# Moving node and query evictions from ScalarE to VectorE and POOL in a macaron block

## The diff under test

The node eviction (bias added to the product of a stage) moves from ScalarE to VectorE. The query eviction on ScalarE, which wrote bf16 part 0, is dropped; VectorE writes the whole biased query in float32 to `q_left`, where it used to write the query less part 0. POOL then makes part 0 from `q_left`, subtracts it in place, and makes parts 1 and 2 as before. The first query of each block (i = 0) is left as it was. The counter of POOL's own steps is renamed, as both users share it.

```diff
@@ scalar @@
-                elif kind == "node":
-                    act.wait_ge(node_product, i + 1)
-                    act.activation(nodes[:, i // R + 1, cols(i)], work, ACT.Identity, bias=bias(i // R, F_NODE_BIAS))\
-                        .then_inc(node_ready, 1)
-                elif kind == "q":
-                    act.wait_ge(q_product, i + 1)
-
-                    wait(act, q_placed[i % R], PLACE * (i // R))
-                    act.activation(q_parts[i % R][:, 0, :], q_product_bank(i), ACT.Identity, bias=bias(i // R, F_Q_BIAS))\
-                        .then_inc(q_first, 1)
@@ vector @@
                 elif kind == "q":
-                    dve.wait_ge(q_first, i + 1)
+                    dve.wait_ge(q_product, i + 1)
                     wait(dve, q_third, i - R + 1)
-                    dve.scalar_tensor_tensor(out=q_left[i % R][:, :], in0=q_product_bank(i), scalar=bias(i // R, F_Q_BIAS),
-                                             in1=q_parts[i % R][:, 0, :], op0=ALU.add, op1=ALU.subtract)\
+                    dve.tensor_scalar(q_left[i % R][:, :], q_product_bank(i), bias(i // R, F_Q_BIAS), None, ALU.add)\
                         .then_inc(q_rest, 1)
...
+                elif kind == "node":
+                    dve.wait_ge(node_product, i + 1)
+                    dve.tensor_scalar(nodes[:, i // R + 1, cols(i)], work, bias(i // R, F_NODE_BIAS), None, ALU.add)\
+                        .then_inc(node_ready, 1)
@@ gpsimd @@
+            steps = itertools.count(1)
...
                 pool.tensor_tensor(out=parts[:, 0, :], in0=m, in1=sh.zero[:, 0:2], op=ALU.add)\
-                    .then_inc(neg_step, 1)
-                pool.wait_ge(neg_step, n + 1)
+                    .then_inc(pool_step, 1)
+                pool.wait_ge(pool_step, next(steps))
...
                 pool.wait_ge(rest, i + 1)
+                if kind == "q" and i > 0:
+                    wait(pool, q_placed[i % R], PLACE * (i // R))
+                    pool.tensor_tensor(out=parts[:, 0, :], in0=left[:, :], in1=sh.zero[:, 0:n], op=ALU.add)\
+                        .then_inc(q_first, 1)
+                    pool.wait_ge(q_first, i + 1)
+                    pool.tensor_tensor(out=left[:, :], in0=left[:, :], in1=parts[:, 0, :], op=ALU.subtract)\
+                        .then_inc(pool_step, 1)
+                    pool.wait_ge(pool_step, next(steps))
                 pool.tensor_tensor(out=parts[:, 1, :], in0=left[:, :], in1=sh.zero[:, 0:n], op=ALU.add)\
                     .then_inc(second, 1)
```

More of the change, by code:

```diff
@@ L8 @@
+import itertools
 from contextlib import ExitStack
@@ L357, in ffn @@
         scores_ready, max_done = sem("scores_ready"), sem("max_done")
-        neg_step, neg_split, neg_turned, neg_placed = sem("neg_step"), sem("neg_split"), sem("neg_turned"), sem("neg_placed")
+        pool_step, neg_split, neg_turned, neg_placed = sem("pool_step"), sem("neg_split"), sem("neg_turned"), sem("neg_placed")
         shifted_ready, exp_done, mix_done, mixed_ready = (
```

## What the kernel has to compute

```
x = x + 0.5 * ffn(layernorm(x))
x = x + attention(layernorm(x))      # 16 heads of 64, rotary, causal
x = x + 0.5 * ffn(layernorm(x))
```

```
for c in range(6):
    nsrc = min(c + 1, 5); snode = c - nsrc
    q = ew[c,0] * (nodes[c-1] @ We[eq] + be[eq])
    k = ew[c,1] * (nodes[snode] @ We[ek] + be[ek])
    v = ew[c,2] * (nodes[snode + nsrc//2] @ We[ev] + be[ev])
    o = mha(q, k, v, Wq[c], Wk[c], Wv[c], Wo[c])
    nodes[c] = act_w[c] * o + q
out = layernorm(nodes[5]) * g + b
```

## Where the time went without the edit

| what | value |
|---|---|
| median of 3 runs | 616.85 us |
| lowest and highest run | 608.07 and 655.77 us |
| profiled execution, slowest core | 613.3 us |
| span of the other cores in it | 604.0 to 610.0 us |
| TensorE (PE) busy | 557.8 us, 91% |
| ScalarE (ACT) busy | 451.3 us, 74% |
| VectorE (DVE) busy | 414.4 us, 68% |
| POOL (GpSimd) busy | 192.7 us, 31% |

### One profiled run, no edit

How to read it: one execution, slowest core, us unless ns; L and a number is a source line. 1 busy time by engine, 2 the same in 40 slices (tenths; PEclk the granted TensorE clock), 3 DMA queues, 4 the chain that set the end, 5 groups by cost and what they waited for, 6 DMA issues and landing times. The chain is left out here.

```text
span 613.3 us, 22340 instructions; the slowest of 8 cores (604.0 to 613.3 us)
## 1 busy us (share of the span) xinstructions
PE 557.8 (91%) x6599; PEld 384.4 (63%) x6599; DVE 414.4 (68%) x897; ACT 451.3 (74%) x1069; POOL 192.7 (31%) x554
## 2 busy tenths in 40 slices
PE   6999889999999998796999888999899999999994
PEld 3567667767777766334555654466577776767663
DVE  4777636777777764548887862777667776777763
ACT  5386738989899988254557652498789898898884
POOL 5432312423324221065444200442423324243210
PEclk9899959999999999998999999899999999999998
DMA  3344921311413110021111100223501415151100
GB/s 96 73 100 75 282 37 23 64 38 45 63 27 76 23 27 2 2 56 39 45 36 44 26 2 1 62 54 44 78 18 46 63 24 77 24 80 29 25 6 19
DMA packets 56225, 29.92 MB, mean 49 GB/s; under 512 B 43664, under 2 KB 53264, under 8 KB 55952
## 3 DMA queue, kind: packets, MB, share of 16 engines
q1 hardware_dynamic: 56112, 28.49, 22.9%
HBM read 6.18 MB, written 0.26 MB: 11 GB/s over the span
## 5 line engine op out<-in xcount | busy, mean ns | idle before, releaser
L761 DVE TENSOR_REDUCE ffn_neg_max<-ffn_score 128x1 f32<-128x512 f32 x384 | 247.9, 686 | 102.2 <-PE ffn_score L466 95.5
L654 ACT ACTIVATE ffn_probs<-ffn_shifted 128x512 f32<-128x512 f32 x384 | 228.9, 596 | 20.5 <-PE ffn_shifted L490 14.7
L490 PE MATMUL ffn_shifted<-queries,keys 128*128 128x128 bf16 x1536 | 149.5, 219 | 1.8 <-ACT queries L662 1.3
L466 PE MATMUL ffn_score<-keys,queries 96*128 96x512 bf16 x368 | 131.9, 382 | 9.8 <-DVE ffn_neg_max L761 9.0
L490 PEld LDWEIGHTS ffn_shifted<-queries,keys 128*128 128x128 bf16 x1536 | 107.6, 98 | 42.9 <-issue 20.4
L902 POOL TENSOR_TENSOR neg_parts<-ffn_neg_max,zero 128x2 bf16<-128x2 f32 x192 | 38.7, 201 | 255.1 <-DVE ffn_neg_max L761 252.3
L503 PE MATMUL ffn_mix<-ffn_probs,values 128*32 128x128 f32 x3072 | 106.3, 280 | 2.8 <-ACT ffn_mixed L669 1.2
L503 PEld LDWEIGHTS ffn_mix<-ffn_probs,values 128*32 128x32 f32 x3072 | 81.2, 111 | 15.5 <-issue 9.6
L662 ACT ACTIVATE queries<-ffn_neg 32x256 bf16<-32x256 f32 x192 | 72.4, 377 | 6.3 <-PE ffn_neg L475 1.5
L466 PEld LDWEIGHTS ffn_score<-keys,queries 96*128 96x128 bf16 x368 | 35.8, 97 | 29.8 <-issue 18.1
L905 POOL TENSOR_TENSOR neg_parts<-ffn_neg_max,neg_parts 128x2 bf16<-128x2 f32 x192 | 38.5, 201 | 27.6 <-POOL neg_parts L902 0.4
(11 more groups left out here) (152 smaller groups left out, 757.3 us busy)
## 6 DMA issues: line engine op xcount, KB each, us to landing
queries<-ffn_q_parts SPq DMA_DIRECT2D x288, 32.0 KB, 2.0
keys<-ffn_k_parts SPq DMA_DIRECT2D x66, 128.0 KB, 4.3
fold_given<-in_cells SPq DMA_DIRECT2D x6, 513.5 KB, 5.6
aw_weights<-in_attention_weights SPq DMA_DIRECT2D x1, 2048.0 KB, 11.0
a_q_swap<-a_q_raw SPq DMA_DIRECT2D x28, 64.0 KB, 2.0
a_k_swap<-a_k_raw SPq DMA_DIRECT2D x28, 64.0 KB, 2.0
aw_tables<-in_rope SPq DMA_DIRECT2D x1, 512.0 KB, 12.4
x<-in_x SPq DMA_DIRECT2D x1, 256.0 KB, 2.8
```

The lines of the kernel that those rows point to most:

```text
L466: pe.matmul(score_bank[:, item % SCORE_BANKS, :], queries[t % R][0:TERM_ROWS, h, q * P:(q + 1) * P], keys[c % 2][0:TERM_ROWS, h, :], start ...
L490: mm = pe.matmul(shifted_bank[:, k, at * RB:(at + 1) * RB], keys[t // R % 2][:, h, j * P:(j + 1) * P], queries[t % R][:, h, :], start=True ...
L654: act.activation(probs[g % CHAIN][:, h, j:j + count, :].rearrange("p j q -> p (j q)"), shifted_bank[:, k, :], ACT.Exp).then_inc(exp_done, 1)
L761: dve.tensor_reduce(neg_max[n % 4][:, k:k + 1], score_bank[:, item % SCORE_BANKS, :], AX.X, ALU.max, negate=True).then_inc(max_done, 1)
```

## Expected

The prediction took TensorE to bound the feed-forward blocks; 2 to 5 us gained from ScalarE's relief, less 1 to 2 us more waiting on VectorE, was put at net 1 to 4 us, from 616.85 to 613.5 us, range 605 to 621.

## Timing with the edit

The kernel needs nearly the same time, 0.42% more.

The kernel after takes 616.46 us (median of 20 runs), the kernel before in the same series 613.63 us (20 runs). The ratio of their times is 1.0042, with a 95% interval from 1.0024 to 1.006: about 2.6 us slower, less than 2% but clear of the noise. (Disturbed executions are left out of the ratio, not out of the medians.) The first three runs of before, 616.85 us in the middle, had stood 3 us above its later median. The profiled execution of after has a span of 615.1 us on its slowest core, core 3 as in the profile before.

What follows compares the result with a forecast made beforehand.

Steps and rivals of the forecast that it cites:

- TensorE bounds the stretch, and the gain is capped at about 12 us.: Both feed-forward blocks: TensorE idles only 2.9 us in 100, so over roughly 430 us any gain is at most about 12 us.
- ScalarE's relief shortens TensorE's waits on it by 2 to 5 us.: Feed-forward blocks: ScalarE, losing 34 us of evictions, is looser by 7%, shortening TensorE's few waits by 2 to 5 us.
- VectorE's new evictions mostly fill a gap; its wait grows by 1 to 2 us.: Ahead of VectorE's maxima: 8 us of new work against 47.6 us idle; the 9.0 us wait grows 1 to 2 us.
- POOL's 92 passes lie off the path.: Feed-forward blocks: POOL gains 92 passes of 427 ns, 39 us, but had finished far ahead of its next split.
- The parts leave 2 us later, and 12 us of slack to their first use absorb that.: Query placements: parts leave some 2 us later; five positions of 2.4 us before first use give about 12 us slack.
- The strongest way to the other side: the node eviction ahead of a maximum, 630 us.: Node evictions before awaited maxima: 48 cost 0.3 us each, 14 us, about 630 us; slower by over 2% given 0.08.

## Afterwards

### Why the prediction was wrong

The main cause of the measured outcome: the query change makes the first three of a query's six placements leave late, and the DMA queue issues the weights of the next cell behind them in program order. TensorE waited 4.1 us for those weights as a mean of the cores, 1.5 us before. Delaying the placements in this way in the kernel before, with no compute work moved, made it 0.59% slower (616.55 us against 612.82). Issuing the weights first in the kernel after made it 0.6% faster than the kernel before (609.62 us against 613.39).

The forecast was a gain of 1 to 4 us; the measured change is a loss of 2.6 us. That 616.46 us lies within the stated 605 to 621 says little: the range reached to both sides of the starting 616.85 us, and that was itself 3 us above what the same kernel took over 20 runs.

- **"TensorE bounds the stretch, and the gain is capped at about 12 us."** Right for the steady stretch: from 130 to 230 us TensorE was busy 97.1 of 100 us before and 97.6 after. The cap carried that stretch over to both whole blocks, and the loss arose outside it: from 60 to 95 us, where the cells' weights are waited for, TensorE was idle 4.6 of 35 us even in the kernel before (slowest core).
- **"ScalarE's relief shortens TensorE's waits on it by 2 to 5 us."** Wrong, and it gave the sum its sign. ScalarE was loaded to 90% in the steady stretch, but from 130 to 230 us the trace names no wait of TensorE on ScalarE, only 2.2 us on VectorE's maxima. The few on ScalarE lie outside that stretch. The wait for the turned heads was 2.1 us before and 2.2 after; that for the node 1.0 us in both, behind ScalarE in the kernel before and behind VectorE after. The term measured about nothing in place of 2 to 5 us. (Even as stated, 2 to 5 gained less 1 to 2 lost is 0 to 4 us, not 1 to 4.) The freed time shows up as idle ahead of the exponentials, 10.5 us before and 24.6 after in the stretch from 30 to 250 us.
- **"VectorE's new evictions mostly fill a gap; its wait grows by 1 to 2 us."** The gap was right, the growth did not come: 9.0 us in both. The node eviction took 351 ns, foreseen at 341, and with it alone moved the kernel was 0.24% faster (interval of the ratio 0.9956 to 0.9995). Whether that is relief of ScalarE is open.
- **"POOL's 92 passes lie off the path."** Right for the splits of the maxima. But POOL's first pass, and VectorE's instruction ahead of it, now stood between the query product and the DMA queue.
- **"The parts leave 2 us later, and 12 us of slack to their first use absorb that."** This is the step that failed. For the queries it held: part 0 left 2.4 us later (3.6 against 1.2 us after the start of its product), and TensorE waited 0.2 us for them on the slowest core. The slack was taken of the transfer that moved, and not of what stands behind it in the same queue. The weight loads, issued 4.0 to 5.3 us after the products of the cell before, came 1.1 to 1.6 us later after the change. On the slowest core of the kernel before, two of the three had 0.6 to 0.7 us of slack, and for the last TensorE already waited 1.7 us.
- **"The strongest way to the other side: the node eviction ahead of a maximum, 630 us."** The wrong rival. It did not happen, and the one that did cost 2.6 us, not 14.
- **The price of a wait.** The mean wait grew by 2.6 us (2.3 of it at the three loads behind query placements) and the stretch from the weight products of cell 2 to those of cell 5, in which these loads are used, by 3.2 us, from 32.9 to 36.1. Behind the last of them the kernel after lost nothing more: from its weight products to the attention block the eight cores took 180.4 us as a mean before and 180.0 after, and 177.8 in the kernel before with its loads issued first. So a low clock behind the wait is a cost that both kernels pay, and part of what early loads give back, but not the difference between the two: from 40 to 100 us the mean granted clock was 0.93 before and after, and 0.98 to 0.99 with the loads issued first. On the slowest core after it was 0.50, the 1.2 GHz level, from 80 to 95 us, behind 3.98 us of idle time. The Trainium skill, "TensorE: Matmul & The Clock Gate", section "What's actually happening", says that the throttled state is the default and that activity releases it. The trace of that core agrees: the low clock follows the idle time.

The larger gain lay elsewhere. Issuing the loads first in the kernel before, with nothing else changed, brought 0.83% (608.58 us against 613.39), more than the predicted gain of the change. With the loads issued first in both, the kernel after was 0.2% slower than the kernel before, with overlapping intervals: whether the moved work itself costs anything is not settled.

### What to carry to other kernels

When a change makes a transfer start later, ask first what is issued behind it by the same engine, and what already waits for that; the slack of the moved transfer says nothing of it. Put a load that depends on nothing ahead of stores or placements that wait for compute. And relief of an engine that is 90% busy is worth only the waits on it that the bounding engine shows in the stretch where the relief falls.

### What the runs showed of the hardware

- The order of the DMA issues in SyncE's program was worth more (0.83% and 1.0%) than where 34 us of evictions ran (0.42%). The Trainium skill, "DMA: Bandwidth & Descriptors", section "Issuing engines are not separate DMA queues", says that initiating DMAs from several engines saves only the sequencer's time, usually small. Here six placements held the sequencer for 3.7 to 5.2 us, waits for their parts included, and 1.1 to 1.6 us more ahead of each load cost 0.4% of the kernel. A second issuing engine for the loads was not tried.
- The Trainium skill, "DMA: Bandwidth & Descriptors", section "Rules for kernel authors", advises to issue a load early and to wait for it late; the runs agree, with 0.83% for the kernel before and 1.0% for the kernel after (from 1.0042 to 0.994).
- The same 513.5 KB took 4.0 us from issue to landing at a mean DMA share of 0.56, 8.0 us at 1.07, and 12.3 us when issued right behind 2048 KB of attention weights (each once, on core 3).
- VectorE evicted 128x128 float32 with a bias from PSUM in 351 ns, ScalarE in 368 ns: the choice between them moved hardly any busy time.
